# The last tiles of a perceiver layer: order of TensorE's residual products, filling products, and a split of the last transposes

**Profile.** The page is one execution under the profiler, slowest core; times in us unless marked ns, Lnnn a source line. Parts: engine busy times, 40 slices in busy tenths (PEclk is TensorE's granted clock), DMA queues, the critical chain, the costliest instruction groups (busy, mean ns, idle before and its releaser), DMA issues.

```text
span 479.0 us, 5934 instructions
## 1 busy us (share of the span) xinstructions
PE 385.5 (80%) x1880; PEld 303.8 (63%) x1880; DVE 447.5 (93%) x684; ACT 361.1 (75%) x950; POOL 7.4 (2%) x22
## 2 busy tenths in 40 slices
PE   1997639998998998998898897982998799547685
PEld 1886537787877876886786786882885355113343
DVE  6699999999999999999999999999997878999992
ACT  2569986997997997997897897877339568667763
POOL 2001000000000000000000000000000000000000
PEclk9998969999999999999999999996999999858957
DMA  7990000220220220220230140050200000000001
GB/s 232 355 292 0 0 1 1 89 88 1 90 88 2 88 89 1 82 95 1 65 112 1 46 130 1 1 177 1 86 3 0 0 3 0 1 0 0 23 23 44
DMA packets 27070, 27.65 MB, mean 58 GB/s; under 512 B 1184, under 2 KB 26784, under 8 KB 27040
## 3 DMA queue, kind: packets, MB, share of 16 engines
q1 hardware_dynamic: 26736, 27.27, 17.9%
q0 software_dynamic: 160, 0.01, 0.0%
q10 hardware_dynamic: 144, 0.00, 0.0%
HBM read 26.22 MB, written 1.05 MB: 57 GB/s over the span
## 4 chain that ended last, share of the span: by engine, by line
DVE 79%; PE 10%; ACT 7%; issue 2%; DMA 1%; SPq 0%; ACTq 0%
DVE focus_words L1290 8%; DVE mask L1370 8%; DVE focus_words L1270 8%; DVE sorted L1326 4%; DVE level L1296 4%; DVE level L1297 4%; DVE sorted L1327 4%; DVE merge L1339 4%; PE bank L815 3%; DVE sorted L1199 3%; DVE amax L1168 2%; DVE sorted L1332 2%; DVE sorted L1331 2%; DVE keymax L1329 2%; DVE merge L1337 2%
## 5 line engine op out<-in xcount | busy, mean ns | idle before, releaser
L815 PE MATMUL bank<-WkT,rows_T 128*128 128x256 f32 x512 | 126.3, 394 | 33.1 <-ACT rows_T L433 33.1
L815 PEld LDWEIGHTS bank<-WkT,rows_T 128*128 128x128 f32 x512 | 96.3, 196 | 50.5 <-ACT rows_T L433 38.5
L910 PE MATMUL bank<-ctx_words,focus_words 128*128 128x257 f32 x512 | 114.9, 382 | 3.5 <-ACT focus_words L532 3.5
L910 PEld LDWEIGHTS bank<-ctx_words,focus_words 128*128 128x128 f32 x512 | 99.3, 196 | 16.0 <-ACT focus_words L532 5.5
L520 ACT ACTIVATE focus_words<-focus_words,shift,ff 128x256 f32<-128x256 f32 x136 | 79.8, 590 | 0.6
L486 ACT ACTIVATE focus_words<-bank 128x256 f32<-128x256 f32 x136 | 50.2, 381 | 27.7 <-PE bank L815 27.7
L532 ACT ACTIVATE focus_words<-focus_words,row_scale 128x256 f32<-128x256 f32 x136 | 56.2, 515 | 11.5 <-DVE row_scale L1283 11.5
L433 ACT ACTIVATE rows_T<-bank 128x512 f32<-128x512 f32 x78 | 44.3, 595 | 18.3 <-PE bank L788 18.3
L788 PE MATMUL bank<-ident,ctx_words 128*128 128x128 f32 x256 | 37.9, 277 | 3.6 <-DMA ctx_words<-in_ctx_dram 2.9
L1370 DVE TENSOR_TENSOR mask<-focus_words,fifth 128x2048 bf16<-128x2048 f32 x17 | 39.0, 2292 | 0.5
L1290 DVE TENSOR_TENSOR focus_words<-focus_words,mask 128x2048 f32<-128x2048 f32 x17 | 38.5, 2267 | 0.0
(11 more groups left out here) (198 smaller groups left out, 591.8 us busy)
## 6 DMA issues: line engine op xcount, KB each, us to landing
ctx_words<-in_ctx_dram SPq DMA_DIRECT2D x32, 512.0 KB, 3.9
ctx_words<-in_L_ffn_gate_w_dram SPq DMA_DIRECT2D x2, 1024.0 KB, 7.9
ctx_words<-in_L_ffn_up_w_dram SPq DMA_DIRECT2D x2, 1024.0 KB, 8.9
xs<-in_x_dram SPq DMA_DIRECT2D x4, 256.0 KB, 5.1
ctx_words<-in_L_ffn_down_w_dram SPq DMA_DIRECT2D x2, 512.0 KB, 10.3
ctx_words<-in_L_ffn_down_w_dram SPq DMA_DIRECT2D x1, 1024.0 KB, 4.9
out_dram<-xs SPq DMA_DIRECT2D x3, 256.0 KB, 2.1
gateT<-in_L_attn_W_qkv_dram SPq DMA_DIRECT2D x1, 512.0 KB, 6.4
```

What stands on the lines that cost most here:

```text
L815: ins = pe.matmul(proj_bank[m][:, t * D:(t + 1) * D], rows_T[:, m % 2, 2 * t + k, :], WT[:, k, :], start=(k == 0), stop=(k == KT - 1))
L910: ins = pe.matmul(sum_bank[k][:, 0:GW], heads_half(expo[slot][:, t, :], k), ctx_ring[:, s, t, :], start=(s == 0 and t == 0), stop=(s == PE ...
```

**Old kernel.**

| | before |
|---|---|
| time, median of 3 (us) | 479.9 |
| the profiled execution's own time (us) | 480.76 |
| its span in the profile (us) | 479.0 |
| VectorE busy (us, share of the span) | 447.5 (93%) |
| TensorE matmuls busy | 385.5 (80%) |
| ScalarE busy | 361.1 (75%) |
| VectorE's share of the chain that ended last | 79% |
| TensorE's share of that chain | 10% |

**Task.**

```python
def _L0_ffn_ref(x, gate_w, up_w, down_w, s_in, s_in_down):
    ...
    def fake_quant_nvfp4(x, global_scale):
        ...
        sc = jnp.clip(amax / FP4_MAX * global_scale, 0.0, FP8_MAX)
        sc8 = sc.astype(jnp.float8_e4m3fn).astype(jnp.float32)
        dq = sc8 / global_scale
        ...
        q = jnp.sign(xb) * _FP4_VALS[jnp.digitize(a, _FP4_MIDS)]
        return (q * dq).reshape(sh)
    ...
    gate_out = nvfp4_linear(x, gate_w, s_in[0])
    up_out = nvfp4_linear(x, up_w, s_in[0])
    hidden = jax.nn.silu(gate_out) * up_out
    return nvfp4_linear(hidden, down_w, s_in_down[0])
x = x + _L0_xattn_ref(_layernorm(x, axis=-1), ctx_1024, ctx_1024, ...)
x = x + _L0_attn_ref(_layernorm(x, axis=-1), ...)
x = x + _L0_ffn_ref(_layernorm(x, axis=-1), ...)
```

**Change tried.** In the last chunk only, TensorE first multiplies six 128x512 bf16 products of weights into bank 0, which nothing reads afterwards, then the residual of tile 6, the transposes of tile 6, the residual of tile 7 and the transposes of tile 7. Those last eight transposes go to two banks, four in each: ScalarE copies the first four, VectorE the other four. Then come both tiles' down products.

```diff
@@ -678,7 +681,9 @@
                 act.wait_ge(oct_in_psum, FFN_OCTS + 2 + t + 1)
                 if t >= 2:
                     act.wait_ge(down_in_psum, t - 1)
-                act.activation(hid_fp4T[:, t % 2, :, :], oct_bank[t % 2][:, :].bitcast(BF16).rearrange("p (k c) -> p k c", k=8),
+                k = 4 if t == T - 1 else 8
+                act.activation(hid_fp4T[:, t % 2, 0:k, :],
+                               oct_bank[t % 2][:, :].bitcast(BF16)[:, 0:k * P].rearrange("p (k c) -> p k c", k=k),
                                ACT.Copy).then_inc(oct_in_sbuf, 1)
 
             def finish_rows(c):
@@ -1042,15 +1047,35 @@
                                        hid_fp4[:, at:at + P], ident_b[:, :])
                 ins.then_inc(oct_in_psum, 1)
 
-            def down(t):
+            def last_oct():
+
+                pe.wait_ge(hid_fp4_ready, T)
+                pe.wait_ge(oct_in_sbuf, FFN_OCTS + T)
+                for half, dst, landed in ((0, oct_bank[1], oct_in_psum), (1, bank[1], last_half_in_psum)):
+                    for b in range(4):
+                        at = HIDDEN + (half * 4 + b) * P
+                        ins = pe.transpose(dst[:, :].bitcast(BF16)[:, b * P:(b + 1) * P], hid_fp4[:, at:at + P],
+                                           ident_b[:, :])
+                    ins.then_inc(landed, 1)
+
+            def down_sums(t):
+
+                return (bank[4] if t == T - 1 else bank[4 + t // 2 % 2])[:, (t % 2) * D:(t % 2 + 1) * D]
+
+            def residual(t):
 
                 c = t // 2
-                dst = (bank[4] if t == T - 1 else bank[4 + c % 2])[:, (t % 2) * D:(t % 2 + 1) * D]
                 if c >= 2:
                     pe.wait_ge(rows_out_ready, c - (t < T - 1))
-                pe.matmul(dst, ident_out[:, :], xs[:, t, :], start=True, stop=False)
+                pe.matmul(down_sums(t), ident_out[:, :], xs[:, t, :], start=True, stop=False)
+
+            def down(t):
+
+                dst = down_sums(t)
                 pe.wait_ge(oct_in_sbuf, FFN_OCTS + 2 + t + 1)
                 for k in range(HIDDEN // P):
+                    if t == T - 1 and k == 4:
+                        pe.wait_ge(last_half_in_sbuf, 1)
                     ins = pe.matmul(dst, hid_fp4T[:, t % 2, k, :], downT[:, k, :], start=False, stop=(k == HIDDEN // P - 1))
                 ins.then_inc(down_in_psum, 1)
 
@@ -1103,10 +1128,23 @@
             for c in range(CHUNKS):
                 for i in range(4 * c + 6, min(4 * c + 10, 4 * CHUNKS)):
                     gate_up(i)
-                hidden_oct(2 * c)
-                hidden_oct(2 * c + 1)
-                down(2 * c)
-                down(2 * c + 1)
+                if c + 1 < CHUNKS:
+                    hidden_oct(2 * c)
+                    hidden_oct(2 * c + 1)
+                    residual(2 * c)
+                    down(2 * c)
+                    residual(2 * c + 1)
+                    down(2 * c + 1)
+                else:
+                    pe.wait_ge(hid_done, 4 * CHUNKS)
+                    for _ in range(FILL):
+                        pe.matmul(bank[0][:, :], gateT[:, 0, 0:P], upT[:, 0, 0:512], start=True, stop=True)
+                    residual(2 * c)
+                    hidden_oct(2 * c)
+                    residual(2 * c + 1)
+                    last_oct()
+                    down(2 * c)
+                    down(2 * c + 1)
 
 
         @block.vector
@@ -1681,6 +1719,11 @@
                         clip_q(tile[u])
                         settle()
                         times_fp8(5 + c, hid_fp4, hid_fp4_ready, tile[u])
+                    dve.wait_ge(last_half_in_psum, 1)
+                    dve.wait_ge(down_in_psum, T - 2)
+                    dve.tensor_copy(hid_fp4T[:, 1, 4:8, :],
+                                    bank[1][:, :].bitcast(BF16)[:, 0:4 * P].rearrange("p (k c) -> p k c", k=4))\
+                        .then_inc(last_half_in_sbuf, 1)
 
 
 # ---- launch: one core; inputs and outputs as the reference has them ----
```

More of the change, by code:

```diff
@@ L64 @@
 BN = 6
+FILL = 6
 def perceiver_layer(nc, x, ctx, Wq, Wk, Wv, Wp, focus, W_qkv, b_qkv, W_gate, b_gate,
@@ L275, in perceiver_layer @@
         ident_out_ready = sem("ident_out_ready")
+        last_half_in_psum = sem("last_half_in_psum")
+        last_half_in_sbuf = sem("last_half_in_sbuf")
         down_in_psum = sem("down_in_psum")
```

**After the run.** New time over old: 0.9953, so close to no change.

The changed kernel takes 477.6 us (median of 5 runs, 477.05 to 478.26), before it 479.9 us (5 runs). The ratio is 0.9953, 95% interval 0.9936 to 0.997: faster by 0.3 to 0.6%, 2.3 us in the medians. Repeated later beside 11 runs of the kernel before (479.55 us), it took 477.25 us, ratio 0.9952 (0.9937 to 0.9966).

A forecast was written before the change was run, and what follows sets the result against it. VectorE was taken to bound the kernel until 470.1 us, then TensorE's tail; shorter transposes and down products and no residuals cut 6.2 to about 2.35 us, 3.8 us less, giving 476.2 us (475.6 to 478.2).

The forecast's parts named there:

- VectorE bounds the kernel up to its last signal, and only the tail behind it can shrink: Whole kernel: VectorE bounds it until it signals the last rounded tile at 470.1 us; the change cannot move the tail's start.
- The residuals leave the chain: 1.8 us: Tail: residuals run in TensorE's wait for VectorE instead, taking 0.96 us and about 0.85 us off the chain.
- The six filling products are what keeps the clock up through the tail: TensorE's wait before the tail: six products, estimated 1.3 us, and the residual fill most of it; full clock expected to hold.
- The tail goes from about 6.2 to 2.35 us plus the last copy: 3.8 us less: TensorE's work after VectorE's signal: transposes 1.04 to about 0.55 us, residuals 1.8 to 0, down products 3.4 to about 1.8.
- If the clock falls all the same: about 478.1 us: Tail at the lower clock despite the filling: only the residuals are saved, and the kernel takes about 478.1 us.
- The split copy matters little: Last copies: tile 7's copy overlaps tile 6's down product, and half a bank each is ready in time.
- The way to the slower side, products that delay the transposes: Last chunk: products at lower clock take 2.6 us, push transposes about 2 us late; 480.2 us, 0.3 us loss; slower 2%.

**Why the prediction was right in direction, and 1.1 to 1.4 us too low.**

The main cause of the gain is that the two residual products left the chain behind VectorE's last signal. With that move alone the kernel took 477.49 us beside 479.55 us for the kernel before, a ratio of 0.9962 (0.9949 to 0.9976); the whole change took 477.25 us beside the same runs, 0.9952 (0.9937 to 0.9966). In an execution of the kernel before that lies near its median (479.5 us) the residuals held 0.96 and 0.43 us of that chain; in every profile with the move they are gone. The rest of what the move brought is that more of the tail ran at full clock, 0.96 us less between two profiles, of which a copy newly on the chain took back about 0.4; whether the move is why the clock held is open. Tail is here the stretch from VectorE's last signal to the end of ScalarE's last copy.

The prediction was 476.2 us (475.6 to 478.2); 477.6 and 477.25 us lie inside the range. It took the gain to be 3.8 us, and the medians moved by 2.3 us. Point by point:

- *VectorE bounds the kernel up to its last signal, and only the tail behind it can shrink.* Right. Over eight profiles of all versions the signal came at 470.02 to 470.81 us. The 0.69 us by which it came later in the first profile of the changed kernel was there at 42 us already; in a second profile of the same kernel it came at 470.38.
- *The residuals leave the chain: 1.8 us.* Right in kind, and 1.8 us (0.96 and 0.85) in the profile it was read from; 1.39 us in the execution near the median, where the second of them ran at full clock.
- *The six filling products are what keeps the clock up through the tail.* This step failed. With the products left out the kernel took 477.03 us (0.9941, 0.9922 to 0.9961), the clock was 1.00 through the tail and the tail was 2.92 us, the same as with them. And in a second profile of the changed kernel, products and all, the clock fell to 0.50 before the last transposes and the tail took 4.12 us. The products are issued as soon as TensorE reaches them, not when the wait ends: where the earlier work ran at full clock, they were over by 465.8 us and TensorE still idled 2.65 us. Pairs of versions that differ in the products alone show no gain from them. Each beside its own runs of the kernel before, the ratio was 0.9941 without them and 0.9953 and 0.9952 with them; with the copy not split it was 0.9962 (0.9949 to 0.9976) without and 0.9955 (0.9938 to 0.9973) with them. The intervals overlap in both pairs, and the differences point opposite ways. That the clock held in the first profile of the changed kernel is, as far as the prediction's reason goes, luck. In the old order, with the residuals still behind the transposes, they do something: the kernel before with the products added had a ratio of 0.9977 (0.9961 to 0.9992), seven of twelve times near 478.3 us and five near 480.
- *The tail goes from about 6.2 to 2.35 us plus the last copy: 3.8 us less.* Exact for the first two profiles, 6.75 to 2.92 us with the last copy, but the first of them had a longer tail than the kernel has at its median. The mis-sized term is the 6.2 us for the kernel before. It was read from one execution (480.76 us) whose tail ran wholly at half clock, and was taken off the median of 479.9 us. A second profile of the unchanged kernel, at 479.5 us, had a tail of 5.27 us, with the clock back up in the second half. From 5.27 to 2.92 us is 2.35 us, and the medians moved by 2.3 us in both comparisons. That they agree so closely is partly chance: the two executions themselves (479.5 and 477.6 us) lie 1.9 us apart, as VectorE's signal came 0.49 us later in the second. The longest tail was not rare either: 18 of 51 times of the unchanged kernel lie from 480.28 to 480.97 us, around the 480.76 us of the first profile, so its median stands between executions with different tails (these times have no profile, so that their tails were long is inferred).
- *If the clock falls all the same: about 478.1 us.* The one profile of the changed kernel in which it fell took 478.38 us, with a tail of 4.12 us; the clock was back at 1.00 by 473 us.
- *The split copy matters little.* Half right. The two half copies were ready in time, as said; but with one copy of the whole bank (1.03 us) the second down product waited for it, and the tail was 3.33 us in place of 2.92: 0.41 us. At half clock it would not show, by an estimate: the first down product took 1.71 us there, longer than the copy that it has to cover. No run tried that.
- *The way to the slower side, products that delay the transposes.* It did not happen. In all four profiles with the products they ran at full clock in 1.46 us, and TensorE still waited 0.98 to 2.65 us for VectorE after them.

What moving the residuals alone saved can be read from the chains of two executions near their medians: a tail of 5.27 us before (479.5 us) and of 3.34 us after (477.48 us), 1.9 us less. The residuals themselves are 1.39 us. The transposes went from 1.04 to 0.63 us and the first down product from 1.42 to 0.87 us (its length at full clock, from the profile of the kernel before with the products added): 0.96 us from the clock. The newly exposed copy and its hand-over took back about 0.4: from the transposes' end to the last copy's start are 2.2 us, where two down products at full clock need 1.76. Whether moving the residuals also makes the clock hold more often is open: both profiles with the move and without the products show full clock and both profiles of the unchanged kernel show a fall, but that is four executions. The times do not decide it: the six with the residuals moved and the copy split, without the products, lie within 0.85 us, the six with the residuals moved alone within 1.2 us, and the tail grew by 1.2 us where the clock fell.

The point at which the clock rises moved from execution to execution: in the same work, between 458 and 467 us, it was back at 1.00 by 460 us in one profile of the changed kernel and by 464 us in the other, and in the two of the kernel before by 464 and by 466 us. The Trainium skill, page "TensorE: Matmul & The Clock Gate", section "What's actually happening", says that "the default state is throttled, and activity releases the throttle", and that the point at which the clock changes moves from run to run because what counts the activity does not start anew with the kernel. The traces agree that the point moves; no run here shows why.

**What to carry to other kernels.**

Work that needs nothing from the last producer belongs into the wait for it; it takes its own length off the chain, at either clock, less what comes onto the chain in its place (here about 0.4 us of a copy, which the split then took off). Filler in front of such a wait is spent as soon as the engine reaches it, and may leave the late part of the wait as empty as before. Take the tail's length from more than one execution, or at least compare the profiled execution's own time with the median before a sum is taken off that median.

**What the runs showed of the hardware.**

- The same code had a tail of 6.75 and of 5.27 us in two executions, and of 2.92 and 4.12 us in two of the changed kernel, by the granted clock alone: the work in them is the same. That is more than the split copy is worth.
- The clock fell in the tail after TensorE had idled 1.98, 3.46 and 2.65 us before the first group of the last transposes, and held in the five profiles where it had idled 0.98 to 1.73 us. It fell 0.01 to 0.5 us behind the end of that first group, not in the idle stretch itself. In two profiles (the changed kernel without the split, the old order with the products) it also fell at 462.1 and 462.0 us, behind 2.67 us of idle time, a group of transposes and 0.64 us more of idle time. These are eight executions, and they show no threshold. An early rise of the clock ends the previous work sooner and so makes the idle stretch longer: in the two falls with the longer idle stretches (2.65 and 3.46 us) the clock had been back since 459.3 and 463.1 us, in the one with 1.98 us only since 465.9 us.
- ScalarE's copy of 128x1024 bf16 out of PSUM took 1.02 us and of 128x512 0.60 us; VectorE's copy of 128x512 took 0.42 us.
- The transposes follow the clock like other products: eight took 0.62 us at a granted clock of 1.00 and 1.04 us at 0.50.
